# A two-layer graph network on one core: six buffers for x, and node rows transposed one step later

### What is the reference?

```python
# x: 100000 x 128 f32; src, dst: 25000 edges, dst sorted
def L0(x, src, dst):                       # message passing
    messages = concat([x[src], x[dst]]) @ W_msg + b_msg
    agg = segment_sum(messages, dst, N)
    return concat([x, agg]) @ W_upd + b_upd
def L1(x, src, dst):                       # attention with self loops, 4 heads
    h = (x @ W.T).reshape(N, 4, 32)
    alpha = leaky_relu(sum(h * att_src)[src] + sum(h * att_dst)[dst])   # edges and self loops
    e = softmax of alpha over the edges of each dst
    return segment_sum(h[src] * (e + 1), dst, N)
x = layernorm(x + L0(x, src, dst))
x = layernorm(x + L1(x, src, dst))
```

### What does the change do?

`x_in` gets six buffers in place of four, indexed by the group's number modulo six, and a load is issued five groups ahead in place of three. In stage B the transposes of node rows, their copy, the product behind them, the copies out of it and the store of h each work on a step that is one lower than before, but the making of node rows (`make_x1`) and their store keep their step. Behind the last step the rest is drained.

```diff
@@
     A_N, B_N, G_N, S_N = 24, 19, 2, 5
     A_FROM = 6
+    X_N = 6
     B0 = A_N
     G0 = B0 + B_N
@@
-        x_in = sb("x_in", [P, 4, J * D])
+        x_in = sb("x_in", [P, X_N, J * D])
@@
-        x_loaded, out_stored = sems("x_loaded", 4), sems("out_stored", 4)
+        x_loaded, out_stored = sems("x_loaded", X_N), sems("out_stored", 4)
@@
                 n, u, k = g
-                if not isinstance(n, int) or n >= 4:
-                    sp.wait_ge(xt_made, n - 3)
-                if isinstance(n, int) and n == NG - 1:
-                    sp.dma_start(x_in[0:TAIL, k, :], x_tail).then_inc(x_loaded[k], 16)
-                elif isinstance(n, int):
-                    sp.dma_start(x_in[:, k, :], x_main[n]).then_inc(x_loaded[k], 16)
+                b = n % X_N
+                if n >= X_N:
+                    sp.wait_ge(xt_made, n - X_N + 1)
+                if n == NG - 1:
+                    sp.dma_start(x_in[0:TAIL, b, :], x_tail).then_inc(x_loaded[b], 16)
                 else:
-                    sp.dma_start(x_in[:, k, :], x_main[bass.ds(n, 1)].rearrange("a p f -> (a p) f")
-                                 ).then_inc(x_loaded[k], 16)
+                    sp.dma_start(x_in[:, b, :], x_main[n]).then_inc(x_loaded[b], 16)
             def store_out(g):
@@
                                  ).then_inc(out_stored[k], 16)
-            def ahead(g, by=3):
+            def ahead(g, by=X_N - 1):
                 n, u, k = g
@@
                         v0, v1, early, first = part
                         sp.dma_start(late_of(late_idx, part), dst_inner[early:P, v0 * ST:v1 * ST]).then_inc(late_idx_saved, 16)
+                if v < X_N - 4:
+                    load_x(group(3 + v))
                 for g in gs:
                     dense(g)
@@
                     load_src(u)
                 load_src_h(v - 1)
-                store_h(v - 2)
+                store_h(v - 3)
                 store_node(v - 1, None, (v - 1) % 2)
                 for g in gs:
@@
                 for g in gs:
                     dense(g)
-                if v >= 2:
-                    store_h(v - 2)
+                if v >= 3:
+                    store_h(v - 3)
                 if not first:
                     load_src_h(v - 1)
@@
             load_src_h(NV - 1)
+            store_h(NV - 3)
+            store_node(NV - 1, None, 0)
             store_h(NV - 2)
-            store_node(NV - 1, None, 0)
             store_out(LAST_B)
             load_x(ahead(gap[1]))
@@
                 n, u, k = g
                 parts = parts_of(g)
-                pe.wait_ge(x_loaded[k], 16 * (u + 1))
+                pe.wait_ge(x_loaded[n % X_N], 16 * (n // X_N + 1))
                 atleast(pe, xt_ready, n)
                 for j in range(J):
-                    mm = pe.transpose(bank[:, XT_BANK, j * P:j * P + parts], x_in[0:parts, k, j * D:(j + 1) * D],
+                    mm = pe.transpose(bank[:, XT_BANK, j * P:j * P + parts], x_in[0:parts, n % X_N, j * D:(j + 1) * D],
                                       ident[0:parts, 0:parts])
                 mm.then_inc(xt_made, 1)
@@
                 for g in gs:
                     transpose_x(g)
-                if v >= 2:
-                    e4(v - 2)
+                if v >= 3:
+                    e4(v - 3)
                 for g in gs:
                     make_yz(prior(g))
                 e2(v, s)
-                if not first:
-                    e3(v - 1, (s + 1) % 2)
+                if v >= 2:
+                    e3(v - 2, s % 2)
                 if not is_end(v):
                     e1(v + 1, i, s + 1)
@@
             pe.matmul(bank[:, 5, D:D + 1], carry_from[:, :], deg[:, T - 1:T], start=True, stop=True).then_inc(carry_made, 1)
             over_b_steps(step_b)
+            e4(NV - 3)
+            transpose_x(gap[0])
+            e3(NV - 2, (NV - 2) % 2)
+            make_yz(LAST_B)
             e4(NV - 2)
-            transpose_x(gap[0])
-            make_yz(LAST_B)
+            transpose_x(gap[1])
             e3(NV - 1, (NV - 1) % 2)
-            transpose_x(gap[1])
+            make_yz(gap[0])
             e4(NV - 1)
-            make_yz(gap[0])
             def soft_matmul(count, lhsT, rhs, region):
@@
             def step_b(v, i, s, gs, first):
-                if v >= 2:
-                    keep_h(v - 2)
+                if v >= 3:
+                    keep_h(v - 3)
                 for g in gs:
                     dense_stats(prior(g))
-                if not first:
-                    keep_e3(v - 1)
+                if v >= 2:
+                    keep_e3(v - 2)
                 if not is_end(v):
                     keep_e1(v + 1, (s + 1) % 2)
@@
             keep_e1(0, 0)
             over_b_steps(step_b)
+            keep_h(NV - 3)
+            keep_e3(NV - 2)
+            dense_stats(LAST_B)
             keep_h(NV - 2)
-            dense_stats(LAST_B)
             keep_e3(NV - 1)
             keep_h(NV - 1)
@@
                 if not first:
                     make_x1(v - 1, (s + 1) % 2, 16 * stored_before(v - 1, i, s - 1))
-                if v >= 2:
-                    keep_a(v - 2)
+                if v >= 3:
+                    keep_a(v - 3)
                 for g in gs:
                     finish_dense(prior(g))
@@
             keep_xt(gap[0])
             make_x1(NV - 1, (NV - 1) % 2, 16 * ((NV - 1) // 2))
+            keep_a(NV - 3)
+            finish_dense(LAST_B)
             keep_a(NV - 2)
-            finish_dense(LAST_B)
             keep_xt(gap[1])
             keep_a(NV - 1)
```

### What did one profiled run look like?

The page is one execution under the profiler, slowest core; times in us unless marked ns, Lnnn a source line. Parts: engine busy times, 40 slices in busy tenths (PEclk is TensorE's granted clock), DMA queues, the critical chain, the costliest instruction groups (busy, mean ns, idle before and its releaser), DMA issues.

```text
span 1583.6 us, 24692 instructions
## 1 busy us (share of the span) xinstructions
PE 1128.3 (71%) x6615; PEld 887.1 (56%) x6666; DVE 959.0 (61%) x3619; ACT 812.4 (51%) x3392; POOL 796.3 (50%) x830
## 2 busy tenths in 40 slices
PE   1778888887878878851147776877877788888750
PEld 1777777776777777741045665655654454444430
DVE  5356666666777777840045565565578677667660
ACT  0245445444665666630045665665685566656650
POOL 4655555555566666257723323323302555566656
PEclk9999999999999999985568988988998989999975
DMA  2344454444666666730134544555455777777641
GB/s 63 90 135 140 136 158 147 133 145 139 191 216 200 196 207 194 215 119 24 27 102 150 168 149 157 175 149 160 150 186 164 218 230 231 227 219 236 207 128 49
DMA packets 191333, 250.64 MB, mean 158 GB/s; under 512 B 29425, under 2 KB 100088, under 8 KB 191196
## 3 DMA queue, kind: packets, MB, share of 16 engines
q1 hardware_dynamic: 163515, 209.96, 41.3%
q0 software_dynamic: 27680, 39.11, 10.0%
HBM read 144.16 MB, written 117.78 MB: 165 GB/s over the span
## 4 chain that ended last, share of the span: by engine, by line
PE 29%; DVE 20%; issue 17%; ACT 17%; another core or an unknown queue 14%; POOL 2%; DMA 0%; SPq 0%; DVEq 0%; ACTq 0%; POOLq 0%
PE bank L856 10%; ACT squares L1092 8%; PE bank L842 4%; DVE x_t L1411 3%; ACT squares_e L1092 3%; ACT rows L1246 2%; ACT root_z L1107 2%; DVE delta L1572 2%; PE bank L864 2%; PE bank L881 2%; DVE rows L1445 2%; DVE out_st L1432 2%; PE bank L858 1%; PE bank L887 1%
## 5 line engine op out<-in xcount | busy, mean ns | idle before, releaser
L856 PE MATMUL bank<-w_yz,x_t 128*128 128x256 f32 x1568 | 435.5, 409 | 76.0 <-DVE x_t L1411 35.2
L1092 ACT ACTIVATE squares<-bank 128x256 bf16<-128x256 f32 (+1 forms) x784 | 291.3, 378 | 275.9 <-remote 131.0
L856 PEld LDWEIGHTS bank<-w_yz,x_t 128*128 128x128 f32 x1568 | 289.1, 205 | 142.0 <-issue 41.3
L748 POOL DMA_INDIRECT rows<-h_rows,q_i x196 | 196.9, 1005 | 289.5 <-DVE q_i L1514 198.3
L783 POOL DMA_INDIRECT out<-rows,dst_inner x196 | 196.0, 1000 | 144.6 <-ACT rows L1246 75.1
L705 POOL DMA_INDIRECT ring<-in_x,src_i x196 | 186.3, 951 | 141.8 <-PE bank L864 82.7
L842 PE MATMUL bank<-ident,x_in 128*128 128x128 f32 (+1 forms) x784 | 126.6, 287 | 179.5 <-DVE x_t L1411 133.7
L705 POOL DMA_INDIRECT ring<-in_x,heads_all x196 | 189.3, 966 | 127.9 <-PE bank L864 81.1
L1427 DVE RECIPROCAL s_z<-root_z 128x2 f32<-128x2 f32 x382 | 62.3, 163 | 311.4 <-issue 157.8
L842 PEld LDWEIGHTS bank<-ident,x_in 128*128 128x128 f32 (+1 forms) x784 | 95.4, 147 | 229.3 <-issue 225.4
L1432 DVE TENSOR_TENSOR out_st<-bank,s_z 128x256 f32<-128x256 f32 x382 | 162.2, 425 | 13.2
(11 more groups left out here) (310 smaller groups left out, 2224.8 us busy)
## 6 DMA issues: line engine op xcount, KB each, us to landing
x_in<-in_x SPq DMA_DIRECT2D x195, 256.0 KB
out<-out_st SPq DMA_DIRECT2D x195, 256.0 KB
src_rows<-delta SPq DMA_DIRECT2D x49, 264.0 KB
rows<-src_rows SPq DMA_DIRECT2D x49, 264.0 KB
h_rows<-delta SPq DMA_DIRECT2D x49, 264.0 KB
node_rows<-node SPq DMA_DIRECT2D x49, 256.0 KB
ring<-node_rows SPq DMA_DIRECT2D x49, 256.0 KB
sum_rows<-rows SPq DMA_DIRECT2D x49, 256.0 KB
```

The costliest lines, as they stand in the source:

```text
L748: pool.indirect_dma_start(rows[:, t, :], None, h_rows.rearrange("p (t c) -> (p t) c", c=HA), bass.IndirectOffsetOnAxis(ap=q_i[:, t:t + 1], ...
L856: pe.matmul(bank[0:parts, b, j * 256:j * 256 + 256], x_t[:, k % 2, r:r + parts], w_yz[:, :], start=j == 0, stop=True, skip_group_check=True)
L1092: return nc.scalar.activation(squares_to, in_, ACT.Square, scale=float(D) ** -0.5, accum_out=out1)
```

### What were the times without the change?

| what | value |
|---|---|
| median of 3 runs (lowest, highest) | 1589.76 us (1578.93, 1593.42) |
| profiled execution, its span | 1585.37 us, 1583.6 us |
| busy over the span: TensorE, VectorE, ScalarE, GpSimd | 71%, 61%, 51%, 50% |
| 500 to 600 us (stage B): TensorE, VectorE, ScalarE, GpSimd busy | 82.07, 73.87, 62.40, 60.95 us |
| 700 to 790 us (behind B): the same | 14.72, 9.73, 6.86, 69.09 us |
| granted clock of TensorE, mean (500 to 600 us, 700 to 790 us) | 0.903 (0.98, 0.57) |

### What was predicted before the run?

The prediction took a ring of waits between TensorE, ScalarE and VectorE, with no engine full, to set the second stage's step. With no gain from steps or loads, 1589.8 + 4 for the drain gave 1594 us, range 1576 to 1606 us.

### Did it help?

The kernel now needs 0.67% more time.

| | before | after |
|---|---|---|
| median of 33 runs each | 1587.39 us | 1596.14 us |
| ratio, 95% interval | | 1.0067, 1.0047 to 1.0086 |
| profiled execution, its span | 1585.37, 1583.6 us | 1598.62, 1596.9 us |

The change made the kernel slower by 0.67% of 1587 us, about 10.6 us (7.5 to 13.7 us). Two profiled executions alone can't place such an amount, since single runs of one kernel spread over 30 us; the stretches around the change can be compared, though. Between the medians the loss is 8.8 us.

What follows compares the result with a forecast made beforehand.

Steps and rivals of the forecast that it cites:

- No gain inside the steps: Second stage: transposes, ScalarE's copy and second product keep their places in the step; no gain over 49 steps.
- strongest opposite: Second stage: earlier release of transposes by node rows saves 0.5 us over 49 steps, 1566 us; faster by over 1%: 0.12.
- No gain from the loads: Waits before the x transposes: no load among the releasers, so six x buffers count 0 us.
- The extra round: Second stage's drain: one more transpose-copy-product-copy round, 3.6 us, with dense work between perhaps 6 us; 4 in the sum.
- One reason given for the extra round: Second stage's drain: the single h buffer makes the second round wait for the first's store; no separate size.
- That nothing gives the delay back: After the second stage's drain: gathers of h_rows start later by the extra round, and nothing is seen that gives it back.
- the start of the gathers as the path: After the drain: GpSimd's gathers of h_rows wait for the last store of h, so start later by the extra round.

### Why was the prediction right, and one term too small?

**The main cause** is a longer drain of the second stage. The change makes its transposes, copy, product and copy-out work one step later, so a second round of them follows the last node rows. From those rows to the last store of h the kernel needs 9.2 us where it needed 3.9 us, and both the gathers of h and the softmax wait for this drain: behind the last node rows the gathers begin 12.1 us later and not 8.2 us, the softmax 11.8 us and not 7.0 us. A kernel that has only this drain, with all earlier steps and the loads as before, was slower by 0.58% (0.24 to 0.93%). One with three more rounds in place of one, which lengthen the same stretch by 12.3 us, was slower by 0.91% (0.56 to 1.27%), 14.5 us. In the profiled executions the stage with its drain, up to the start of the softmax, took 309.2 to 312.1 us in four kernels without the extra round, 314.8 to 315.7 us in three with it, and 323.4 us with three more.

**No gain inside the steps: right.** The prediction said that the older node rows don't release the transposes earlier, because VectorE's copy of the attention columns out of bank 4 keeps its place right behind the newer node rows and frees the bank the transposes write. The traces bear this out: each of the transposes that waited, 20 before and 22 after, began 0.14 to 0.16 us behind the end of that copy. From 400 to 670 us TensorE waited 14.4 us ahead of these transposes before and 15.3 us after, and stage B took 301.9 us before and 303.6 us after from its first to its last node rows; kernels without the shift lay between 301.9 and 304.8 us. The forecast's strongest opposite, 0.5 us saved per step (24.5 us, so 1565 us and not the 1566 us written), did not happen. The Trainium skill, in "Perfetto Trace Analysis", section "Identifying Performance Opportunities", says that the same gap repeating on the engine that should be saturated can mean too little SBUF or PSUM for the next tile. The trace agrees in this: a wait of some 0.7 us ahead of the transposes comes back through the stage on its busiest engine, and it ends with the copy out of their bank. Whether more PSUM would remove it was not tried.

**No gain from the loads: right within the noise.** The prediction read that TensorE's waits before the x transposes ended with copies of x_t or with issue, never with a load, so that loading five groups ahead had nothing to shorten. Two thirds of that time stood under issue, for which the profile names no releaser, so the reading was weaker than it was taken for. With the six buffers alone the kernel ran at 0.9975 of the time before (0.9948 to 1.0002): no loss, and a gain of up to some 8 us is not excluded.

**The extra round: the right mechanism, sized too small.** It was put at 3.6 us, perhaps 6 with dense work in between, and entered in the sum as 4 us. The trace has 5.3 us, because TensorE's program order puts dense products between the copy and the product behind it: in both rounds the product began 1.16 us behind the end of the copy, where the kernel before needed 0.05 us. In the kernel with three more rounds, those without dense products took 3.50 us each, near the 3.6 us forecast. One reason given for the extra round doesn't show: the second round was to wait for the first's store of h, through the single buffer, but its waits ended with the copy of the attention columns and with the product. The kernel lost 10.6 us in all (7.5 to 13.7 us), or 8.8 us between the medians. That the forecast of 1594 us still came so near the 1596.14 us measured is in part luck: the kernel before ran at 1587.39 us in this comparison, 2.4 us below the median that the forecast started from, and that hid half of the missing 4.8 us.

**That nothing gives the delay back: right for the drain, within wide intervals.** With three more rounds, which delay the last store by 12.3 us, the time rose by 14.5 us (8.9 to 20.2 us). The prediction named the start of the gathers as the path, and that alone gives half back: with 20.3 us of memsets on GpSimd ahead of the first gather, the time rose by 10.0 us (5.9 to 14.0 us). While the memsets ran, the other engines did work that otherwise falls into the run of gathers; in the drain they wait for its rounds instead. That this is why the drain's delay comes through whole is argued from the traces, not tested by a run.

**What stays open.** The drain's 5.3 us is less than the lower bound of the measured loss, 7.5 us. The shift without the loads lost 4.6 us (0.5 to 8.8 us), and the loads without the shift showed no loss, so the parts measured singly add up to less than the whole. Whether the two together cost a few us more, or the spread of the runs accounts for it, isn't settled; from the start of the softmax to the end, single executions of six kernels whose gathers were not held took between 893.9 and 903.8 us, in no order that follows the change. No kernel moved the copy of the attention columns ahead of the node rows or gave it a bank of its own, so what the older node rows would gain without that copy isn't known either.

### What carries over to other kernels?

When a pipeline gets a stage deeper, first ask whether the value that is now older was the last thing its reader waited for; here a bank freed behind it in the same engine's order was. Then price the extra round at the end of the loop, with whatever other work the engines' order puts into it, and look at what starts only when it is done. A deeper prefetch pays only if its reader waits for loads, and where the profile names no releaser, a run with the prefetch alone tells.

### What did the runs show of the hardware?

While GpSimd issues gathers back to back behind the drain, the other engines stand almost still. The busy times from 690 to 800 us of the kernel before (us, span, then busy time and instructions of TensorE, its weight loads, VectorE, ScalarE and GpSimd, then granted clock, DMA share and GB/s):

```profile
690.00:800.00 110.00, 22.68 (x89) 17.13 (x87) 12.90 (x45) 10.02 (x42) 84.41 (x85) 0.59 0.14 34
```

GpSimd issued 85 gathers, the DMA engines were busy for 14% of the time, and no other engine was busy for more than 23 of the 110 us; the granted clock fell to a mean of 0.59 while TensorE idled. The change left this as it was: in the 110 us that begin equally far behind the first gather, TensorE was busy for 22.16 us after. That it comes with the gathers is shown by the kernel that put 20 memsets ahead of them. Its busy times during the memsets, and from some 20 us behind their end:

```profile
693.00:713.30 20.30, 14.04 (x76) 11.18 (x77) 15.99 (x51) 10.28 (x44) 19.21 (x20) 0.83 0.45 121
...
733.30:800.00 66.70, 9.36 (x32) 6.91 (x32) 4.41 (x18) 4.46 (x19) 51.15 (x52) 0.55 0.12 28
```

With GpSimd busy on memsets, TensorE and VectorE worked for 14.04 and 15.99 of 20.3 us; once the gathers had run for some 20 us, they stood almost still here too. By what means the gathers hold the others was not tried.
